# First and third attention: probabilities transposed by TensorE against scores multiplied again in transposed order, the maximum subtracted by small matmuls

### Which function is being tuned?

```
x = x + causal_attention(layernorm(x)) @ Wo + bo        # first, 16 heads of 16
...
raw    = q_latent @ latent_k.T / sqrt(64)               # third
logits = where(causal, raw, -inf)
logits = where(band & causal, raw * 1.5, logits)        # band: |i - j| < 64
attn   = softmax(logits); ctx = attn @ V; out = ctx @ w_out.T
```

### What was edited?

The function `attention` is rewritten from the loads of the heads to the context; both stages use it.

- The scores are multiplied twice: in natural order (queries on partitions) for the maximum alone, and in transposed order (keys on partitions). The exponential of the transposed scores is already in the layout that the values' matmul wants, so the 20 float32 transposes for each head are gone.
- The maximum of each query is split into three bfloat16 parts by GpSimd, turned by one matmul, copied to SBUF, and subtracted from the transposed scores in PSUM by 20 small bfloat16 matmuls of 24 rows for each head (`subtract_max`). The exponential has no bias and no row sum; the sum comes from a column of ones beside the values.
- Units are packed to full banks of 512 columns, five packs a head. ACT makes the high half from SBUF, GpSimd the low half. In the first attention every fifth pack is split by DVE instead.
- In the third attention DVE multiplies the transposed scores by the band (`widen`) and finds the maximum of the natural scores in two steps: a reduction of the far keys, and for the near ones a combined multiplication and maximum (`tensor_tensor_reduce`).
- The stacked rows are 96 and no longer 128 (six products of parts and no longer eight); four heads are loaded ahead and no longer two. Loops over pairs of heads become straight code; all steps of one round are `STEPS` long, with lags of up to 17 packs.

The diff, cut to its core ("..." stands where lines of the functions above are taken out, or lines are left out):

```diff
...
+    SLOTS_HEADS = 4
...
+    PACKS = 5
+    TOTAL = PACKS * NH
+    RING = 5
+    ROWS = HD * 6
+    LINES = PARTS3 * QTOK
+    NEAR = P + BAND
+    c.xn = own("xn", [P, NT, D])
+    parts = [[own(f"parts{a}{m}", [P, PARTS3, TOK], BF16) for m in range(DC)] for a in range(2)]
+    stacked = own("stacked", [P, SLOTS_HEADS, 2, TOK], BF16)
+    v_parts = own("v_parts", [P, NT, NH, PARTS3, VW], BF16)
+    probs = own("probs", [P, RING, SEQ])
+    hi, lo = own("hi", [P, RING, SEQ], F16), own("lo", [P, RING, SEQ], F16)
+    shift_parts = own("shift_parts", [P, 2, PARTS3, QTOK], BF16)
+    shiftT = own("shiftT", [P, 2, P], BF16)[0:LINES]
+    minus = own("minus", [P, QTOK, P], BF16)[0:LINES]
+    rowmax = own("rowmax", [P, 2, QTOK])
+    farmax = own("farmax", [P, 2, QTOK])
+    shift_rest = own("shift_rest", [P, 2, QTOK])
+    csum, inv = own("csum", [P, QTOK, VW]), own("inv", [P, QTOK])
+    ctx = own("ctx", [P, NT, D])
+    ctxT = own("ctxT", [P, 2, D])
+    rest = own("rest", [P, 4, SEQ])
+    causalT = own("causalT", [P, P], BF16)
+    if band:
+        bandT = own("bandT", [P, NEAR])
+        near_scores = own("near_scores", [P, 2, NEAR])
+    NATURAL, TURNED, CROSS, CTX = c.bank[0:2], c.bank[2], c.bank[3:6], c.bank[6:8]
...
+    NATURAL_PACKS = [[(0, 3, 0)], [(0, 2, 0), (0, 0, 384)], [(1, 3, 0)], [(1, 2, 0), (1, 0, 384)],
+                     [(0, 1, 0), (1, 1, 256)]]
+    CROSS_PACKS = [[(0, 0, 0)], [(0, 1, 0), (0, 3, 384)], [(1, 0, 0)], [(1, 1, 0), (1, 3, 384)],
+                   [(0, 2, 0), (1, 2, 256)]]
+    SPLIT_BY_DVE = [] if band else [PACKS - 1]
+    width = lambda m: SEQ - m * P
+    by_dve = lambda g: g % PACKS in SPLIT_BY_DVE
+    pool_splits = lambda g: sum(not by_dve(j) for j in range(g + 1))
+    dve_splits = lambda g: sum(by_dve(j) for j in range(g + 1))
+    SHIFT_LAG, CROSS_LAG = 7, 8
+    EXP_LAG = CROSS_LAG + (1 if band else 0)
+    LOW_LAG, VALUES_LAG = EXP_LAG + 1, EXP_LAG + 3
+    CONTEXT_LAG = VALUES_LAG + PACKS
+    STEPS = TOTAL + CONTEXT_LAG
...
+            def load_head(h):
+                slot, at = h % SLOTS_HEADS, 0
+                for i in range(PARTS3):
+                    n = PARTS3 - i
+                    for a in range(2):
+                        all_rows = c.parts_dram[a][:, h * HD:(h + 1) * HD, :]
+                        src = all_rows[0:n] if a == 0 else all_rows[i:i + 1].to_broadcast([n, HD, TOK])
                         sp.dma_start(stacked[at:at + n * HD, slot, a, :], src)\
                             .then_inc(head_loaded[slot], 16)
+                    at += n * HD
...
+            for h in range(SLOTS_HEADS - 1):
+                load_head(h)
...
+        def _(pool):
+            link = linker(pool, s["shift_step"])
+            pool.memset(v_parts[:, :, :, 1:PARTS3, HD:VW], 0.0)
+            pool.memset(v_parts[:, :, :, 0, HD:VW], 1.0)
+            pool.memset(causalT, 0.0)
+            if band:
+                pool.memset(bandT, 1.5)
+            link(pool.memset(minus, 0.0))
+            pool.affine_select(out=causalT, in_=causalT, compare_op=ALU.is_ge, fill=-1e30, base=0,
+                               pattern=[[1, P]], channel_multiplier=-1)
+            if band:
+                pool.affine_select(out=bandT, in_=bandT, compare_op=ALU.is_gt, fill=1.0, base=BAND,
+                                   pattern=[[-1, NEAR]], channel_multiplier=1)
+            for i in range(PARTS3):
+                link(pool.affine_select(out=minus, in_=minus, compare_op=ALU.not_equal, fill=-1.0,
+                                        base=-QTOK * i, pattern=[[-1, QTOK], [0, P]], channel_multiplier=1))
+            pool.nop().then_inc(s["lines_set"], 1)
+            def shift(h):
+                slot = h % 2
+                at = lambda i: shift_parts[:, slot, i, :]
+                pool.wait_ge(s["max_done"], PACKS * (h + 1))
+                if h >= 2:
+                    pool.wait_ge(s["shift_turned"], h - 1)
+                link(pool.tensor_copy(at(0), rowmax[:, slot, :]))
+                link(pool.tensor_tensor(shift_rest[:, 0, :], rowmax[:, slot, :], at(0), ALU.subtract))
+                link(pool.tensor_copy(at(1), shift_rest[:, 0, :]))
+                link(pool.tensor_tensor(shift_rest[:, 1, :], shift_rest[:, 0, :], at(1), ALU.subtract))
+                pool.tensor_copy(at(2), shift_rest[:, 1, :]).then_inc(s["shift_ready"], 1)
+            def low(g):
+                pool.wait_ge(s["hi_ready"], pool_splits(g))
+                if g >= RING:
+                    pool.wait_ge(s["pv_done"], g - RING + 1)
+                pool.tensor_tensor(lo[:, g % RING, :], probs[:, g % RING, :], hi[:, g % RING, :], ALU.subtract)\
+                    .then_inc(s["lo_ready"], 1)
+            for t in range(STEPS):
+                if t % PACKS == PACKS - 1 and t // PACKS < NH:
+                    shift(t // PACKS)
+                g = t - LOW_LAG
+                if 0 <= g < TOTAL and not by_dve(g):
+                    low(g)
...
+            pe.wait_ge(s["lines_set"], 1)
+            def natural(t):
+                h, p = divmod(t, PACKS)
+                slot, S = h % SLOTS_HEADS, NATURAL[t % 2]
+                if p == 0:
+                    pe.wait_ge(head_loaded[slot], 96 * (h // SLOTS_HEADS) + 96)
+                if t >= 2:
+                    pe.wait_ge(s["max_done"], t - 1)
+                for n, (b, i, at) in enumerate(NATURAL_PACKS[p]):
+                    q0, wide = b * SEQ + i * P, (i + 1) * P
+                    pe.matmul(S[:, at:at + wide], stacked[0:ROWS, slot, 0, q0:q0 + P],
+                              stacked[0:ROWS, slot, 1, b * SEQ:b * SEQ + wide],
+                              start=(n == 0), stop=False, skip_group_check=True)
+                    last = pe.matmul(S[:, at + i * P:at + wide], c.identb, c.causal, start=False,
+                                     stop=True, skip_group_check=True)
+                last.then_inc(s["natural_done"], 1)
+            def turn_shift(h):
+                pe.wait_ge(s["shift_ready"], h + 1)
+                if h:
+                    pe.wait_ge(s["shift_placed"], h)
+                pe.matmul(TURNED[0:LINES, 0:P], shift_parts[:, h % 2, :, :].rearrange("p i u -> p (i u)"),
+                          c.identb, start=True, stop=True).then_inc(s["shift_turned"], 1)
+            def cross(g):
+                h, p = divmod(g, PACKS)
+                slot, S = h % SLOTS_HEADS, CROSS[g % 3]
+                if g >= 3:
+                    pe.wait_ge(s["probs_ready"], g - 2)
+                for n, (b, m, at) in enumerate(CROSS_PACKS[p]):
+                    k0, q0, wide = b * SEQ + m * P, b * SEQ + m * P, width(m)
+                    pe.matmul(S[:, at:at + wide], stacked[0:ROWS, slot, 1, k0:k0 + P],
+                              stacked[0:ROWS, slot, 0, q0:q0 + wide], start=(n == 0), stop=False,
+                              skip_group_check=True)
+                    last = pe.matmul(S[:, at:at + P], c.identb, causalT, start=False, stop=False,
+                                     skip_group_check=True)
+                last.then_inc(s["cross_done"], 1)
+            def subtract_max(g):
+                h, p = divmod(g, PACKS)
+                S = CROSS[g % 3]
+                pe.wait_ge(s["shift_placed"], h + 1)
+                if band:
+                    pe.wait_ge(s["banded"], g + 1)
+                for b, m, at in CROSS_PACKS[p]:
+                    for i in range(m, SEQT):
+                        last = pe.matmul(S[:, at + (i - m) * P:at + (i - m + 1) * P], minus[:, b * SEQT + i, :],
+                                         shiftT[:, h % 2, :], start=False, stop=True, skip_group_check=True)
+                last.then_inc(s["cross_shifted"], 1)
+            def values(g):
+                h, p = divmod(g, PACKS)
+                if by_dve(g):
+                    pe.wait_ge(s["dve_split"], dve_splits(g))
+                else:
+                    pe.wait_ge(s["lo_ready"], pool_splits(g))
+                if p == 0 and h >= 2:
+                    pe.wait_ge(s["ctx_ready"], h - 1)
+                first = p == 0
+                for b, m, at in CROSS_PACKS[p]:
+                    for i in range(m, SEQT):
+                        cols = slice(at + (i - m) * P, at + (i - m + 1) * P)
+                        to = (b * SEQT + i) * PARTS3 * VW
+                        for half in (hi, lo):
+                            last = pe.matmul(CTX[h % 2][:, to:to + PARTS3 * VW], half[:, g % RING, cols],
+                                             v_parts[:, b * SEQT + m, h, :, :], start=first,
+                                             stop=False, skip_group_check=True)
+                            first = False
                 last.then_inc(s["pv_done"], 1)
...
+            for t in range(STEPS):
+                if t < TOTAL:
+                    natural(t)
+                h, at = divmod(t - SHIFT_LAG, PACKS)
+                if at == 0 and 0 <= h < NH:
+                    turn_shift(h)
```

(188 more changed lines are left out.)

11 lines of the change are left out of this document (removed).

### What does the profiler show before the change?

How to read it: one execution, slowest core, us unless ns; L and a number is a source line. 1 busy time by engine, 2 the same in 40 slices (tenths; PEclk the granted TensorE clock), 3 DMA queues, 4 the chain that set the end, 5 groups by cost and what they waited for, 6 DMA issues and landing times. The chain is left out here.

```text
span 1685.6 us, 24791 instructions
## 1 busy us (share of the span) xinstructions
PE 1371.5 (81%) x8069; PEld 1022.8 (61%) x8103; DVE 853.6 (51%) x2049; ACT 682.7 (40%) x1655; POOL 253.3 (15%) x624
## 2 busy tenths in 40 slices
PE   5477669997888595567667999999479999999967
PEld 3355456776354583344446876665368877888756
DVE  6477755554758655788975432122232233322234
ACT  4477723332522342566753322222233433333323
POOL 0000000000025300000000531222014343332110
PEclk9798879997979697778877999999589999999988
DMA  8211102110000000311107811221500000000000
GB/s 285 88 52 53 45 26 85 56 38 0 1 1 1 1 1 6 116 42 49 46 17 207 316 39 32 38 35 25 184 1 1 1 1 1 0 0 1 1 0 25
DMA packets 44640, 80.76 MB, mean 48 GB/s; under 512 B 10888, under 2 KB 26120, under 8 KB 43024
## 3 DMA queue, kind: packets, MB, share of 16 engines
q1 hardware_dynamic: 39968, 74.59, 13.1%
q0 software_dynamic: 4592, 5.13, 2.0%
HBM read 62.99 MB, written 16.72 MB: 47 GB/s over the span
## 5 line engine op out<-in xcount | busy, mean ns | idle before, releaser
L357 PE MATMUL bank<-ident,layer_attention_work 128*128 128x128 f32 x640 | 148.5, 339 | 84.4 <-DVE layer_attention_work L476 53.9
L357 PEld LDWEIGHTS bank<-ident,layer_attention_work 128*128 128x128 f32 x640 | 83.2, 165 | 148.4 <-ACT layer_attention_work L420 70.4
L470 DVE TENSOR_REDUCE layer_attention_work<-bank 128x1 f32<-128x128 f32 (+3 forms) x256 | 125.0, 488 | 49.9 <-PE bank L350 44.7
L430 ACT ACTIVATE layer_attention_work<-bank 128x128 f16<-128x128 f32 (+3 forms) x256 | 112.0, 437 | 94.5 <-PE bank L367 93.4
L420 ACT ACTIVATE layer_attention_work<-bank,layer_attention_work 128x128 f32<-128x128 f32 (+3 forms) x256 | 134.3, 525 | 25.7 <-DVE layer_attention_work L470 25.1
L2511 PEld LDWEIGHTS bank<-layer_attention_kv,layer_attention_probs 128*128 128x128 f32 x1024 | 133.1, 191 | 16.3 <-issue 5.3
L2560 ACT ACTIVATE layer_attention_probs<-bank 128x512 f32<-128x512 f32 x128 | 76.5, 597 | 158.8 <-PE bank L2500 156.2
L2511 PE MATMUL bank<-layer_attention_kv,layer_attention_probs 128*128 128x129 f32 x1024 | 135.6, 275 | 2.1 <-DVE layer_attention_o_tok L2617 1.8
L2500 PE MATMUL bank<-layer_attention_qT,layer_attention_kT 128*128 128x512 f32 x384 | 129.8, 446 | 1.4 <-DVE layer_attention_kT L2603 1.4
L476 DVE TENSOR_TENSOR layer_attention_work<-bank,layer_attention_work 128x128 f16<-128x128 f32 (+3 forms) x256 | 123.1, 481 | 5.6 <-ACT layer_attention_work L430 4.0
L347 PE MATMUL bank<-layer_attention_big 128*128 128x128 bf16 (+3 forms) x224 | 71.4, 319 | 42.4 <-DMA layer_attention_big<-qk_parts 42.4
(11 more groups left out here) (362 smaller groups left out, 2647.4 us busy)
## 6 DMA issues: line engine op xcount, KB each, us to landing
layer_experts_experts<-in_l_routed SPq DMA_DIRECT2D x8, 1920.0 KB
layer_attention_big<-qk_parts SPq DMA_DIRECT2D x128, 96.0 KB
qk_parts<-layer_attention_big SPq DMA_DIRECT2D x8, 768.0 KB, 7.7
layer_attention_big<-qk_parts SPq DMA_DIRECT2D x64, 64.0 KB
layer_experts_combine_b<-combine_weights SPq DMA_DIRECT2D x8, 512.0 KB, 4.2
layer_experts_ring<-in_l_shared SPq DMA_DIRECT2D x10, 384.0 KB, 5.0
sorted_rows<-zerob SPq DMA_DIRECT2D x1, 2944.0 KB, 13.8
layer_experts_rows<-sorted_rows SPq DMA_DIRECT2D x23, 128.0 KB, 2.0
```

What stands on the lines that cost most here:

```text
L357: last = pe.transpose(T_BANKS[k % 2][:, m * P:(m + 1) * P], probs[:, k % 2, m * P:(m + 1) * P], c.ident)
L430: act.activation(hi[:, k % 2, 0:n], T_BANKS[k % 2][:, 0:n], ACT.Copy)\
L470: dve.tensor_reduce(negmax[:, at], S, AX.X, ALU.max, negate=True)\
```

### How long did it take before?

| | |
|---|---|
| median of three runs | 1680.18 us |
| profiled execution, its own time / span | 1687.32 / 1685.6 us |
| PE, DVE, ACT, POOL busy in the span | 81%, 51%, 40%, 15% |
| mean granted TensorE clock, share of full | 0.893 |
| first attention, 42 us stretch from 126.00 us: PE / DVE / ACT / POOL busy | 30.35 / 32.81 / 31.39 / 0.00 us |
| third attention, 42 us stretch from 758.00 us: PE / DVE / ACT / POOL busy | 29.47 / 37.76 / 28.86 / 0.00 us |

### What did the forecast say?

No engine was taken as full; with slack for in-order queues, heads take 7.9 us (first attention) and 9.4 us (third). 1680 us, less 61 saved, plus 10 for filling and draining, is about 1630 us, range 1580 to 1672.

### Faster or slower?

The kernel now needs 1.6% more time.

The kernel with the change takes 1708.7 us (median of four executions, 1707.48 to 1713.86) beside 1682.35 us of the kernel before, measured together. The ratio is 1.016, with a 95% interval of 1.013 to 1.019: slower by 26 us, where about 50 us less had been forecast. The profiled execution took 1709.8 us.

What follows compares the result with a forecast made beforehand.

Steps and rivals of the forecast that it cites:

- So PE stays near 7 us a head: PE in both head loops: 4.6 us of transposes removed, 4.5 to 5 us of scores, subtractions and weight loads added.
- 21 further weight loads: PE, each head: loads added with the second scores and 20 subtractions, 108 ns each in the mean; together 4.5 to 5 us.
- the shorter heads: Both head loops: 16 times 2.0 us saved in the first attention and 16 times 1.8 in the third, 61 us.
- filling and draining: Start and end of the head loops: the longer lags of 17 packs give back some 10 us.
- about 6: DVE in the first attention: maxima (3.4 us), one split pack, the copy and the context, about 6 us a head.
- combined multiply-and-maximum: DVE, third attention: feared at nearly twice its assumed cost, part of the 1710 us case; slower overall had 0.10.
- GpSimd's low halves: GpSimd, both attentions: four or five a head at 1041 ns; feared at 2 us each, making 11 to 12 us a head.
- strongest way to a slower kernel: Multiply-and-maximum and GpSimd's halves cost nearly twice the assumed price, about 1710 us; any slower result had chance 0.10.

### Why was the prediction wrong?

The forecast was 1630 us (1580 to 1672), with 7.9 us a head in the first attention and 9.4 us in the third; measured were 1708.7 us and 11.1 us a head in both.

**The main cause.** Subtracting the maximum with 20 matmuls a head that use 24 of the array's 128 rows, in a stream that no longer has the float32 transposes, kept TensorE at 1.2 GHz through both head loops, and at 1.2 GHz PE's 93 matmuls a head are the bound. The trace of the kernel after shows a granted clock of 0.50 in the stretches of 42 us inside both head loops, with PE busy for 42.00 us of each. With the same 20 matmuls padded by rows of zeros to 128 rows, and nothing else altered, the clock was 0.88 to 1.00 in these stretches of two profiled executions and the kernel took 1637.45 us: a ratio of 0.974 (0.972 to 0.976) to the kernel before, where the change as it stands has 1.016.

**The step that failed: "So PE stays near 7 us a head".** It sized PE from durations and weight loads of a trace in which the clock was 0.84 and 0.81, and tacitly kept that clock. It was taken as a property of the stage, and was in fact one of the stream of matmuls that the change rewrote. PE took 11.1 us a head. The forecast named the clock of the kernel before and never asked what it would be after. The amount of work was sized well: with the subtraction on 128 rows PE was busy for 32 and 30 of 42 us, which is 6.1 us a head in the first attention and 6.6 to 6.9 us in the third, although the sum counts 21 further weight loads where the change adds 37 matmuls, each with its load, and removes 20.

**Why the ordinary expectation did not help.** PE was idle for more than a quarter of these stretches before and is never idle after, and one would think that the clock rises. The Trainium skill puts it so too (page "TensorE: Matmul & The Clock Gate", section "Part 1: The HAM clock gate": "the default state is throttled, and activity releases the throttle", and activity is how busy PE has been). The trace disagrees as far as busy time goes: PE, busy without a gap from 84 to 210 us in the first attention, stayed at 1.2 GHz all the while. What the runs show is that the number of rows in use matters: 40 added bfloat16 matmuls a head on 128 rows gave a clock of 1.00 and 1655.45 us, the same 40 on 24 rows left it at 0.50 and gave 1874.97 us.

**What was right.** With the clock given back, by the padded subtraction, the first attention ran at 7.9 to 8.0 us a head and the third at 9.1 to 9.6 us (7.9 and 9.4 forecast), and the kernel took 1637 us (1630 forecast). The two loops took 46 us less than before the change, where 51 had been forecast: the shorter heads are worth some 60 us, and filling and draining took back 14 of them and not 10. DVE was busy for 6.8 us a head in the first attention and not about 6. Removing 20 float32 transposes a head does pay: 1636.0 us without them and with the padded subtraction, beside 1656.26 us with unused transposes added to the kernel with the change, both at a high clock.

**The combined multiply-and-maximum was no problem.** The forecast had named it and GpSimd's low halves as the strongest way to a slower kernel, at nearly twice their price and 1710 us. It took 417 ns for 192 columns with 82 ns to read the maximum out, beside 363 ns for the plain multiplication of the same width. GpSimd's low half of 512 columns took 1.16 us, 11% above the 1041 ns of another stage from which it was taken, and not the 2 us named there. That the 1710 us came close to the measured time is chance: GpSimd was busy for 21 and 25 of 42 us and waited for the others.

**What stays open.** Neither the lack of transposes nor the 24-row matmuls suffices by itself: putting back either full rows or the transposes raised the clock. Apart from the padded subtraction, which was timed in five executions, each variant of the kernel was timed once; the differences on which the cause rests are 50 us and more. How the chip weighs rows, and how many would do, was not measured. Rows of zeros serve, so products other than zero are not needed for it.

### What carries over to other kernels?

When a change rewrites PE's stream of matmuls, treat the clock as an output of the change: read the granted clock of the stage first after it, and ask how many rows of the array the new matmuls use. Small matmuls on few rows can be padded to 128 rows with zeros at next to no cost in PE time (217 ns at 24 rows and 218 ns at 128 at the full clock; 302 and 314 ns at half of it); here that was worth 71 us. PE busy for 100% at a clock of 0.50 is the sign to look for, and a run with padded rows or with unused dense matmuls tells whether the clock is the loss.

### What did the runs show of the hardware?

- Adding work made the kernel faster: 640 unused float32 transposes took 52 us off (1708.7 to 1656.26 us), since they brought the clock from 0.50 to 1.00.
- A DVE copy of 128x512 from float32 to float16 in SBUF has three durations here: 0.43 us with no GpSimd instruction beside it (once in the kernel after, at 224.8 us), 0.85 us in the steady heads of the kernel after, and 1.42 us in those of the kernel with the padded subtraction. What differs is when GpSimd's subtraction of 128x512, which makes a low half from SBUF, runs. The order of instructions around the copy, first in the kernel after, then with the padded subtraction (start us, duration us, engine, line, operation):

```profile
136.93 1.15 POOL L350 TENSOR_TENSOR layer_attention_lo<-layer_attention_probs,layer_attention_hi 128x512 f16<-128x512 f32 x1 [1.34 <-ACT layer_attention_hi L508]
...
137.51 0.85 DVE L575 CAST layer_attention_hi<-layer_attention_probs 128x512 f16<-128x512 f32 x1
```

```profile
141.02 1.16 POOL L352 TENSOR_TENSOR layer_attention_lo<-layer_attention_probs,layer_attention_hi 128x512 f16<-128x512 f32 x1 [0.48 <-ACT layer_attention_hi L510]
...
141.04 1.42 DVE L577 CAST layer_attention_hi<-layer_attention_probs 128x512 f16<-128x512 f32 x1
```

  GpSimd ends at 138.08 and 142.18 us, and the copy 0.28 us later both times, however early it began. The kernel with scores and subtraction on 128 rows shows the other order too. By the recorded starts, where GpSimd's subtraction begins 17 to 24 ns before the copy (3 of the 16 copies there), the copy takes 1.42 us and the subtraction 1.16 us, as above. Where it begins 10 to 14 ns before (11 of them), the copy takes 0.42 us and the subtraction 1.44 us, 0.28 us longer:

```profile
113.55 1.44 POOL L352 TENSOR_TENSOR layer_attention_lo<-layer_attention_probs,layer_attention_hi 128x512 f16<-128x512 f32 x1 [0.46 <-ACT layer_attention_hi L510]
...
113.56 0.41 DVE L577 CAST layer_attention_hi<-layer_attention_probs 128x512 f16<-128x512 f32 x1
```

  So one of the two waits for the other, and here a lead of 14 or of 17 ns went with which one did. The Trainium skill (page "SBUF — State Buffer", section "SBUF: two separate sides") has DVE and GpSimd share a pair of ports that one of them holds for a whole instruction while the other blocks; the traces agree with that.
